# One product of the two gate weights for the second mixture, made on the chip between attention batches

## The diff under test

The product WG1 = wred x wgT (256x8) is made once, and each gate multiplies the transposed batch by it directly. The 16-row intermediate XR1 goes, with its copy by ScalarE and one PSUM bank per gate. The work on the weights is in three steps: `wg_scale` (the norm, VectorE alone) ahead of attention batch 1, `wg_norm` (transposes of wred and of the normed weights) ahead of batch 2, and `wg_fold` (the product) ahead of batch 3. A gate takes 4 interleaving steps fewer.

```diff
+        wredT, WG1 = BZ("wredT", 16, D), BZ("WG1", 128, 2, E)
...
                 last = b + 1 == NB
+                if b == 1:
+                    p["wg_scale"]()
+                if b == NB - 2:
+                    p["wg_norm"]()
                 if last:
-                    p["wg_norm"]()
+                    p["wg_fold"]()
...
 # TensorE
             def wg_norm():
                 k = psum_m.take()
                 w.wait_ge(*k.before)
+                w.wait_ge(sem("d_we"), 3 * 16)
+                for c in range(2):
+                    pe.transpose(k.ap[0:16, c * 128:(c + 1) * 128], wred[:, c, :], ident[:, :])
                 w.wait_ge(sem("wgn"), 1)
-                pe.transpose(k.ap[0:16, 0:E], wgt[:, 32:48], ident[0:E, 0:E]).then_inc(k.full, 1)
+                pe.transpose(k.ap[0:16, D:D + E], wgt[:, 32:48], ident[0:E, 0:E]).then_inc(k.full, 1)
+                wg_done[2] = k.ev
+
+            def wg_fold():
+                k = psum_m.take()
+                w.wait_ge(*k.before)
+                w.wait_ge(*wg_done[2])
+                for c in range(2):
+                    ins = pe.matmul(k.ap[:, c * E:(c + 1) * E], wredT[:, c * 128:(c + 1) * 128], wgT[:, :], start=True, stop=True)
+                ins.then_inc(k.full, 1)
+                wg_done[3] = k.ev
 
             def gate(b):
...
                 w.wait_ge(*kx.ev)
+                w.wait_ge(*wg_done[3])
                 k = psum_m.take()
                 w.wait_ge(*k.before)
-                for c in range(2):
-                    ins = pe.matmul(k.ap[0:16, 0:S], wred[:, c, :], XT1[:, c, :], start=c == 0, stop=c == 1)
-                ins.then_inc(k.full, 1)
-                yield
-                yield from pause(GAP)
-                w.wait_ge(*k.ev)
-                k = psum_m.take()
-                w.wait_ge(*k.before)
-                for t in range(4):
-                    ins = pe.matmul(k.ap[:, t * E:(t + 1) * E], XR1[:, t * 128:(t + 1) * 128], wgT[:, :], start=True, stop=True)
+                for t in range(4):
+                    for c in range(2):
+                        ins = pe.matmul(k.ap[:, t * E:(t + 1) * E], XT1[:, c, t * 128:(t + 1) * 128], WG1[:, c, :], start=c == 0, stop=c == 1)
                 ins.then_inc(k.full, 1)
...
 # ScalarE, gate
-                k = psum_m.take()
+                psum_m.skip(1)
                 w.wait_ge(sem("xg"), b + 1)
                 w.wait_ge(sem("d_hl1"), 16 * b)
                 act.activation(HL1[:, :, 0:D], XQ[:, :, :], ACT.Copy).then_inc(sem("x_hi1"), 1)
-                yield
-                w.wait_ge(*k.mm)
-                act.activation(XR1[:, :], k.ap[0:16, 0:S], ACT.Copy).then_inc(k.out, 1)
-                yield from pause(GAP)
-                psum_m.skip(1)
...
 # VectorE
-            def wg_norm():
-                v.memset(R1.Mc[:, :], 0.0)
+            def wg_scale():
                 w.wait_ge(sem("d_we"), 3 * 16)
...
                 v.tensor_scalar(wgt[:, 32:48], wg8[:, :], wgt[:, 18:19], None, ALU.mult, ALU.bypass).then_inc(*c.up("wgn"))
+
+            def wg_norm():
                 k = psum_m.take()
                 w.wait_ge(*k.mm)
-                v.tensor_copy(wgT[:, :], k.ap[0:16, 0:E]).then_inc(k.out, 1)
+                v.tensor_copy(wredT[:, :], k.ap[0:16, 0:D])
+                v.tensor_copy(wgT[:, :], k.ap[0:16, D:D + E]).then_inc(k.out, 1)
+
+            def wg_fold():
+                v.memset(R1.Mc[:, :], 0.0)
+                k = psum_m.take()
+                w.wait_ge(*k.mm)
+                v.tensor_copy(WG1[:, :, :], k.ap[:, 0:2 * E].rearrange("p (c e) -> p c e", c=2)).then_inc(k.out, 1)
```

More of the change, by code:

```diff
@@ L362, in build @@
                 ("eX0", [0, 1], N0), ("eU0", [2, 3, 4], 2 * N0), ("eD0", [5, 6, 7], N0), ("cT", [4, 5], 2 * NB), ("cY", [6, 7], 4 * NB),
-                ("M", [0, 1, 2, 3], (64 + 2 + 4 + 3 + 6) * NB + 7 * (NB - 1) + 1), ("S2", [4, 5, 6], 64 * NB), ("o", [7], 4 * NB), ("R", [4, 5, 6, 7], 7 + 2),
+                ("M", [0, 1, 2, 3], (64 + 2 + 4 + 3 + 5) * NB + 7 * (NB - 1) + 2), ("S2", [4, 5, 6], 64 * NB), ("o", [7], 4 * NB), ("R", [4, 5, 6, 7], 7 + 2),
                 ("eX1", [0, 1], N1), ("eU1", [2, 3, 4], N1), ("eD1", [5, 6, 7], N1)):
@@ L717, in gate @@
                 yield from pause(GAP)
-                for n in (GAP, GAP, GAP + 1):
+                for n in (GAP, GAP):
                     M.skip(1)
@@ L743, in sync_program @@
                        route=nop, experts=experts, combine_begin=nop, combine=combine, first_loaded=first_loaded, clear=clear, norms=nop, qprep=qprep, load_half=load_half,
-                       load_v=load_v, maxima=maxima, attend_loads=attend_loads, attend=attend, wg_norm=lambda: M.skip(1), gate=gate,
+                       load_v=load_v, maxima=maxima, attend_loads=attend_loads, attend=attend, wg_scale=nop, wg_norm=lambda: M.skip(1), wg_fold=lambda: M.skip(1), gate=gate,
                        attend_done=attend_done, finish=finish))
@@ L1204, in tensor_program @@
                        moe_pre=moe_pre, tables=tables, gate_weights=gate_weights, route=route, experts=experts, combine_begin=nop, combine=combine, first_loaded=nop, clear=nop, norms=nop, qprep=qprep, load_half=nop,
-                       load_v=lambda b: pause(1), maxima=maxima, attend_loads=nop, attend=attend, wg_norm=wg_norm, gate=gate,
+                       load_v=lambda b: pause(1), maxima=maxima, attend_loads=nop, attend=attend, wg_scale=nop, wg_norm=wg_norm, wg_fold=wg_fold, gate=gate,
                        attend_done=nop, finish=nop))
@@ L1470, in scalar_program @@
                        moe_pre=moe_pre, tables=tables, gate_weights=lambda: Y.skip(1), route=route, experts=experts, combine_begin=nop, combine=combine, first_loaded=nop, clear=nop, norms=nop, qprep=qprep, load_half=nop,
-                       load_v=lambda b: pause(1), maxima=maxima, attend_loads=nop, attend=attend, wg_norm=lambda: psum_m.skip(1), gate=gate,
+                       load_v=lambda b: pause(1), maxima=maxima, attend_loads=nop, attend=attend, wg_scale=nop, wg_norm=lambda: psum_m.skip(1), wg_fold=lambda: psum_m.skip(1), gate=gate,
                        attend_done=nop, finish=nop))
@@ L2018, in gate @@
                     yield from pause(GAP)
-                psum_m.take()
-                yield
-                yield from pause(GAP)
                 k = psum_m.take()
@@ L2051, in vector_program @@
                        combine_begin=combine_begin, combine=combine, first_loaded=nop, clear=nop, norms=norms, qprep=qprep, load_half=nop,
-                       load_v=lambda b: pause(1), maxima=maxima, attend_loads=nop, attend=attend, wg_norm=wg_norm, gate=gate,
+                       load_v=lambda b: pause(1), maxima=maxima, attend_loads=nop, attend=attend, wg_scale=wg_scale, wg_norm=wg_norm, wg_fold=wg_fold, gate=gate,
                        attend_done=nop, finish=finish))
@@ L2200, in gate @@
                 pool.dma_start(E1.rows[b * S:b * S + S].rearrange("(t p) d -> p t d", p=128), HL1[:, :, :]).then_inc(sem("d_hl1"), 16)
-                yield from pause(4 * GAP + 2)
+                yield from pause(3 * GAP + 1)
             order(dict(start=nop, kv_load=nop, loads1=nop, loads2=nop, pre=pre, s_exp=s_exp, rest=rest, mlp=mlp, kv=kv, split=skip_split,
@@ L2205, in pool_program @@
                        combine_begin=nop, combine=lambda b: pause(6), first_loaded=nop, clear=nop, norms=nop, qprep=qprep, load_half=nop,
-                       load_v=lambda b: pause(1), maxima=lambda b, ahead=None: pause(66), attend_loads=nop, attend=attend, wg_norm=nop, gate=gate,
+                       load_v=lambda b: pause(1), maxima=lambda b, ahead=None: pause(66), attend_loads=nop, attend=attend, wg_scale=nop, wg_norm=nop, wg_fold=nop, gate=gate,
                        attend_done=nop, finish=nop))
```

## The program it belongs to

```python
def _L1_ffn_ref(hidden_states, w_red, wg, W1, b1, W2, b2):
    B, T, E, C, H, G = (2, 512, 8, 256, 512, 16)
    x = hidden_states.reshape(-1, c)
    x_red = x @ w_red                                   # 256 -> 16
    wg_n = wg / jnp.maximum(jnp.linalg.norm(wg, axis=1, keepdims=True), 0.0001)
    logits = x_red @ wg_n.T                             # 16 -> 8
    gates = jax.nn.softmax(logits, axis=1)
    scores = jnp.max(gates, axis=1)
    idx = jnp.argmax(gates, axis=1)
    ...                                                 # expert idx of each token: 256 -> 512, gelu, 512 -> 256
    o = o * scores[:, None]
x = x + _L1_ffn_ref(_layernorm(x, axis=-1), ...)
```

## Where the time went without the edit

| | before |
|---|---|
| median of 3 runs | 1150.71 us (1147.64 to 1152.71) |
| profiled execution, its span | 1151.16 us, 1149.3 us |
| TensorE (PE) busy | 975.5 us, 85% |
| VectorE (DVE) busy | 740.4 us, 64% |
| ScalarE (ACT) busy | 479.1 us, 42% |
| GpSimd (POOL) busy | 281.5 us, 24% |
| 909 to 914 us, start of the last attention batch | PE 3.83, DVE 4.13, ACT 2.21 us busy |
| 914 to 1005 us, last attention batch with gates 0 to 2 | PE 77.9, DVE 43.6, ACT 52.0 us busy |
| 1005 to 1037 us, gate of batch 3 and routing | PE 19.8, DVE 21.0, ACT 9.1 us busy |

### One profiled run, no edit

The page is one execution under the profiler, slowest core; times in us unless marked ns, Lnnn a source line. Parts: engine busy times, 40 slices in busy tenths (PEclk is TensorE's granted clock), DMA queues, the critical chain, the costliest instruction groups (busy, mean ns, idle before and its releaser), DMA issues.

```text
span 1149.3 us, 20650 instructions
## 1 busy us (share of the span) xinstructions
PE 975.5 (85%) x6905; PEld 588.1 (51%) x6905; DVE 740.4 (64%) x1952; ACT 479.1 (42%) x1055; POOL 281.5 (24%) x242
## 2 busy tenths in 40 slices
PE   6879889869898899999998776878989897867883
PEld 3556455636555578888874532233333242335662
DVE  3484677785888666666653376796767856265654
ACT  3443626333423344444341312455665566433221
POOL 0333614433311244434320001100100011114541
PEclk8999989989997999999999986799988897898997
DMA  9442020012525411111117464513280013241225
GB/s 292 144 129 110 1 74 1 19 30 80 149 72 184 143 51 49 45 51 49 52 35 210 89 159 69 92 30 66 57 129 2 17 52 117 77 144 52 69 65 175
DMA packets 69506, 98.64 MB, mean 86 GB/s; under 512 B 6528, under 2 KB 56960, under 8 KB 66976
## 3 DMA queue, kind: packets, MB, share of 16 engines
q1 hardware_dynamic: 60000, 63.75, 20.1%
q0 software_dynamic: 9408, 33.56, 10.8%
HBM read 70.10 MB, written 27.13 MB: 85 GB/s over the span
## 4 chain that ended last, share of the span: by engine, by line
PE 48%; DVE 29%; DMA 9%; ACT 6%; issue 5%; POOL 2%; SPq 1%; DVEq 0%; ACTq 0%; POOLq 0%
PE pb L1001 10%; PE pb L1018 7%; DVE MX L1940 5%; PE pb L1106 4%; PE pb L1019 3%; PE pb L1130 2%; PE pb L766 2%; DMA xr<-rows,gi 2%; PE pb L835 2%; PE pb L789 2%; PE pb L1084 2%; PE pb L845 2%; PE pb L984 2%; PE pb L1054 2%; PE pb L1161 1%
## 5 line engine op out<-in xcount | busy, mean ns | idle before, releaser
L1363 ACT ACTIVATE m<-pb,b1m 128x128 f32<-128x128 f32 x404 | 115.4, 369 | 179.1 <-PE pb L1001 142.7
L1420 ACT ACTIVATE EX<-pb 128x512 f32<-128x512 f32 x256 | 137.0, 598 | 116.9 <-PE pb L1130 116.1
L1940 DVE TENSOR_REDUCE MX<-pb 128x1 f32<-128x512 f32 x256 | 158.2, 683 | 41.8 <-PE pb L1084 41.6
L1001 PE MATMUL pb<-xt,w1h 128*128 128x128 f16 x1616 | 157.4, 221 | 3.7 <-issue 2.9
L1018 PE MATMUL pb<-w,mh 128*128 x404 | 150.0, 381 | 5.9 <-DVE ml L1851 5.6
L760 PE MATMUL pb<-identh 128*128 128x512 f16 x558 | 138.9, 406 | 15.7 <-DVE UZ L1585 8.9
L1001 PEld LDWEIGHTS pb<-xt,w1h 128*128 x1616 | 120.6, 99 | 41.9 <-issue 6.3
L1001 PE MATMUL pb<-xt,w1l 128*128 128x128 f16 x808 | 113.1, 221 | 0.1
L1019 PE MATMUL pb<-w,ml 128*128 x404 | 110.4, 273 | 0.0
L2152 POOL DMA_INDIRECT outs<-ob,di x62 | 61.9, 998 | 181.0 <-DVE ob L1866 179.2
L760 PEld LDWEIGHTS pb<-identh 128*128 128x128 f16 x558 | 55.8, 103 | 88.7 <-issue 20.7
(11 more groups left out here) (319 smaller groups left out, 1592.1 us busy)
## 6 DMA issues: line engine op xcount, KB each, us to landing
SR<-in_w1m SPq DMA_DIRECT2D x20, 512.0 KB, 4.1
SR<-in_w2m SPq DMA_DIRECT2D x14, 512.0 KB, 4.8
GB<-outs SPq DMA_DIRECT2D x12, 512.0 KB, 6.7
KS<-kd SPq DMA_DIRECT2D x48, 128.0 KB, 5.8
SRW<-in_w2m SPq DMA_DIRECT2D x10, 512.0 KB, 5.4
QS<-qd POOLq DMA_DIRECT2D x18, 256.0 KB, 9.7
kd<-KHL POOLq DMA_DIRECT2D x8, 512.0 KB, 6.0
vd<-VAB POOLq DMA_DIRECT2D x4, 1024.0 KB, 4.4
```

The lines of the kernel that those rows point to most:

```text
L1001: ins = pe.matmul(k.ap[:, h4 * TOK:(h4 + 1) * TOK], wt[:, bass.ds(regs[j], 128)], M.xt[j % 2][:, xc, :], start=i == 0, stop=i == 5)
L1363: ins = act.activation(M.m32[x % 2][:, h4, :], k.ap[:, h4 * TOK:(h4 + 1) * TOK], M.func, bias=M.b1[:, bass.ds(reg + 4 * g + h4, 1)], scale ...
L1420: act.activation(EX[m % len(EX)][:, i, :], k.ap, ACT.Exp, scale=0.25).then_inc(k.out, 1)
L1940: v.tensor_reduce(mx[:, t, 2 * s + j:2 * s + j + 1], k.ap, AX.X, ALU.max).then_inc(k.out, 1)
```

## Expected

It took TensorE's program order in the last attention batch and batch 3's serial gate chain to set the pace: 2.0 + 2.5 + 1.0 - 0.7 = 4.8 us less, predicting 1146.0 us, range 1141.0 to 1151.0 us.

## Measured

Run time went up by 0.74%.

| | before | after |
|---|---|---|
| median of 42 runs each | 1154.46 us (1143.01 to 1163.43) | 1161.24 us (1151.58 to 1181.13) |
| ratio after/before | | 1.0074, 95% interval 1.0055 to 1.0094 |
| span of the profiled execution | 1149.3 us | 1161.1 us |
| TensorE busy there | 975.5 us | 985.2 us |
| granted TensorE clock there, mean | 0.92 | 0.906 |

A forecast was written before the change was run, and what follows sets the result against it.

The forecast's parts named there:

- The step that failed: Gates 0 to 2: TensorE issues 1.2 us less each and no longer waits for XR1; 2.5 us should reach the end.
- the way to the slower side: All four gates: shifted interleaving and bank ring lose 2 us per gate, plus some clock; 1157 us; slower by over 0.5%: 0.10.
- Gate 3, forecast 2.0 us: Batch 3's serial gate chain: new product about 1.7 us, logits copied sooner; gain 1.3 or 2.7 us, taken as 2.0 us.
- The start of the last batch, forecast 1 us: Last attention batch: TensorE's 0.72 us wait for normed weights, and VectorE at the first gate some 3 us sooner; 1 us gained.
- with the transposes and bank turns: Steps on the weights: transposes and fold, with their bank turns, add an estimated 0.7 us.
- The norm ahead of batch 1, forecast free: Start of attention batch 1: the norm's 3.5 us of VectorE steps move where VectorE sat idle 5.20 us, costing nothing.

## Afterwards

### Why the prediction was wrong

The prediction said 1146.0 us, 4.8 us less; the kernel became 0.74% slower, about 8.5 us, with a median of 1161.24 us. Of the 15 us in between, 4 us lie in the start: three executions of the kernel before had given 1150.71 us, 42 gave 1154.46 us.

**The main cause.** With the new form of the gates TensorE is granted half clock for longer, mostly in the last attention batch. A look at the stretch from the last row maxima to the first statistics of batch 3's gate shows it. There the clock was 0.82 and 0.87 in two traces of the kernel before and 0.78 and 0.76 in two of the changed one: 32 against 50 us at half clock, and the stretch took 107.6 us in place of 103.8 us. Over whole executions the mean clock fell from 0.920 to 0.909 (86 and 56 executions), 26 us more at half clock. With the three steps on the weights alone and the old gates it was 0.917; with the change and the old interleaving steps 0.913, and with half of the new product 0.911. So most of the lost clock comes with the new form of the gates. With 24 wide filling multiplications added to the changed kernel the mean clock was 0.918, and the ratio 1.0025 (0.9983 to 1.0068), which points the same way.

An estimate of the price: from execution to execution of one kernel, one us more at half clock went with 0.29 us more time (0.27 to 0.32, 194 executions). The 26 us then cost about 7.5 us, near the measured 8.5 us, and little of the forecast 4.8 us of savings is left to subtract. The measured 8.5 us are uncertain by about 2 us, the estimate by about 1 us. That the clock falls is measured; that it makes up nearly the whole loss is this estimate. The Trainium skill, TensorE: Matmul & The Clock Gate, in the table of terms ahead of its part on the clock gate, puts the penalty of throttled time at that time x (1 - K/N), half of it at half rate; the 0.29 measured here is less, and it is the figure used. A likely reason is that TensorE holds only 49% of the chain that ended last in the changed kernel's profile, so that some of its time at half clock delays nothing.

**The step that failed** was "in gates 0 to 2 TensorE issues 1.7 us in place of 1.89 plus 1.05 us ... about two thirds should reach the end: 2.5 us". It took TensorE work as a cost alone. Its length was nearly right: 1.95 us at full clock in gates 1 and 2, so 1 us less for each gate. In each gate four multiplications of 512 columns and eight of 8 columns went, and sixteen of 8 columns came (as the traces count them). In the 25 us that hold gate 2's product the clock was 0.66, 0.59 and 0.70 in three traces of the changed kernel, where the kernel before had 0.80, 0.98 and 0.98. The clock had no term in the sum; it stood only as "some clock lost" in the way to the slower side, which laid the loss on the interleaving and the banks. With the interleaving steps of before put back, the clock in the stretch was still 0.76.

**Gate 3, forecast 2.0 us.** Two traces of each kernel give a gain of 0.9 us from the statistics to the gather indices (22.9 and 22.0 us on average). Two things were mis-sized. The product ran at half clock there in all three traces of the changed kernel, so it took 3.58 us and not 1.7 us. And the forecast set it against an old product of 1.89 us, read from one trace at full clock; in two others of the same kernel the old product took 3.37 and 3.43 us. So which clock batch 3's gate meets is not fixed by the kernel before alone. The estimate also went by transposes, 8 loads in 0.85 us, while the kernel before held the same product, in the first mixture's gate: 1.85, 1.85, 1.95 and 3.58 us in its four batches. And of the 1.0 to 2.5 us by which the logits were copied sooner, 0.8 us or more went again up to the gather indices, which came 9.0 us after the copy before and 9.8 to 10.2 us after. The Trainium skill, TensorE: Matmul & The Clock Gate, section on loading the stationary operand, has a load's time go by its columns, P / 1.2 in ns: by an estimate from it 16 loads of 128 columns take 1.7 us. The trace shows more, 1.95 us at full clock and 3.58 us at half, for the loads with their multiplications, and that decides.

**The start of the last batch, forecast 1 us.** VectorE was to reach the first gate some 3 us sooner. It began gate 0's statistics 4.2 us after the last maxima in all three traces before, and 4.5, 3.2 and 3.2 us after: it waited 3.74, 2.46 and 2.44 us for the fold (the product of the two weights), which stands behind attention work in TensorE's order. An engine freed of 3.5 us of work was put behind another one. The fold itself took 1.02, 0.61 and 0.61 us on TensorE; with the transposes and bank turns it was forecast to cost 0.7 us, which no run takes apart.

**The norm ahead of batch 1, forecast free: right.** It took 3.1 us, and VectorE still waited 2.14 us for TensorE behind it. From there to the last row maxima three traces of the changed kernel took 129.4, 123.4 and 130.7 us, and three of the kernel before 129.0, 126.6 and 126.3 us.

**What stays open.** Two traces of each kernel place 3 us of the 8.5 us, all three 6.7 us. The rest was not placed in rows: the part ahead of the change scatters by 5 to 17 us between traces of the kernel before alone. Two later sets of the changed kernel gave ratios of 1.003 (0.9987 to 1.0073) and 1.0043 (0.9997 to 1.0089), so the size of the loss is sure only from the 42 executions. That the steps on the weights cost nothing isn't shown: with them alone the ratio was 1.0004 (0.9974 to 1.0035), but the plain mean was 3 us above the kernel before, the mean clock lay between the two kernels, and in the one trace the time to the gather indices was 129.6 us, as in the changed kernel. What property of the gate's new form lowers the clock isn't settled either: with half of the narrow product the clock of the stretch was 0.76, with all of it 0.78 and 0.76, with twice of it 0.76. That fits wide work being missing better than narrow work being harmful, but a narrow product beside the old wide one wasn't tried, nor were the gaps in TensorE's work varied by themselves. And with half the product the ratio was 0.9999 (0.9969 to 1.0029), a gain that its trace and its plain mean (2 us above the kernel before) don't show.

### What to carry to other kernels

Where a trace shows TensorE changing between its two clock levels, its work may also be what keeps its clock: price a change that trades wide multiplications for narrow ones at both levels, and look for how far the granted clock has to fall to eat the gain (here, at 0.29 us for one, 3 to 4 us at half clock undid 1 us of work). Read the price of a slow clock from many executions of one kernel, where nothing but the clock differs. Before pricing a multiplication by one of another kind, look in the trace for the same shape, loads and all, and in more than one trace for the clock it met. Where executions scatter by 5 us and the change moves 8, compare the mean clock and time of many executions and cut several traces at the same instruction; one pair of traces put most of the difference where nothing was changed.

### What was not expected of the hardware

TensorE busy for 92% of 25 us (22.99 us, 979.8 to 1004.8 us in the second trace of the changed kernel) was granted a clock of 0.59, and busy for 84% (20.93 us, 976.7 to 1001.7 us in the third of the kernel before) it was granted 0.98. In these two rows the busy share, which also counts the longer time of the same work at half clock, doesn't tell which level is granted. The Trainium skill, TensorE: Matmul & The Clock Gate, part 1, has the clock gate follow how busy the array has been, with the full clock for the busy state; these two rows don't follow the profile's busy share.

The same program, the kernel before, reached the same instruction ahead of batch 1 at 780.0, 785.4 and 797.0 us, in executions of 1151.16, 1150.23 and 1163.32 us.
